# A decoder of four layers: last self attention with padded rotary keys, norms behind products in two column parts

### What is the reference?

```python
x = x + L0_attn(norm(x)); x = x + L0_xattn(norm(x), ctx); x = x + L0_ffn(norm(x))
x = x + L1_attn(norm(x)); x = x + L1_xattn(norm(x), ctx); x = x + L1_ffn(norm(x))
x = x + L2_attn(norm(x)); x = x + L2_xattn(norm(x), ctx); x = x + L2_ffn(norm(x))
x = x + L3_attn(norm(x)); x = x + L3_xattn(norm(x), ctx); x = x + L3_ffn(norm(x))

def L3_attn(x):                                  # NH, HD, RD = 16, 128, 64
    kv_c = x @ W_kvd + b_kvd                     # 128 latents
    keys_c, values = heads(kv_c @ W_ku + b_ku), heads(kv_c @ W_vu + b_vu)
    keys_r = rope(heads(kv_c @ W_kr + b_kr))     # 64 a head
    q_c = x @ W_qd + b_qd                        # 384 latents
    queries_c, queries_r = heads(q_c @ W_qu + b_qu), rope(heads(q_c @ W_qr + b_qr))
    scores = (queries_c . keys_c + queries_r . keys_r) / sqrt(192)
    probs = softmax(causal(scores))
    return concat(probs @ values) @ W_o + b_o
```

### What was edited?

In the last self attention the rotary keys of a pair of heads are stored with zeros in the other head's 64 partitions, so that one product over 128 partitions and 224 columns makes the rotary scores of two heads; one mask of 448 columns serves a quad, and quads hold consecutive heads. Latents come in a bank each and are handed on one at a time. The turns lie between the two halves of the keys, values come last, scores are made a quad at a time ahead of the first turns, and output products lie between the values' products. At seven norms (and at the end of the kernel) the product before is made in two parts of 256 columns in two banks, and added and measured a part at a time; the other norms take their statistics in two instructions. In the cross attention of the third layer the temporary of the rotary queries lies in PSUM, and the zeros are set by VectorE and not by GpSimd.

```diff
+HALVES = (slice(0, D // 2), slice(D // 2, D))
...
+def row_stats(dve, g, n, ready):
+
+    dve.bn_stats(g.six[:, n, :], g.x[:, 0, HALVES[n]]).then_inc(ready, 1)
+
+
+def add_rows(dve, g, banks, y, x_done, stats=None):
+
+    for n, cols in enumerate(HALVES):
+        x = g.x[:, 0, cols]
+        dve.wait_ge(y, n + 1)
+        dve.tensor_tensor(x, x, banks[n][0:S, cols], ALU.add).then_inc(x_done, 1)
+        if stats:
+            dve.wait_ge(x_done, n + 1)
+            row_stats(dve, g, n, stats)
...
+def halves_matmul(pe, banks, lhsT, rhs, done, chunks=DC):
+
+    for n, cols in enumerate(HALVES):
+        rows_matmul(pe, banks[n][0:S, cols], lhsT, rhs[:, :, cols], chunks).then_inc(done, 1)
...
     def vector(dve):      # l2_xattn
+        for b in range(2):
+            rows = slice(R * (1 - b), R * (1 - b) + R)
+            ins = dve.memset(qrZ[rows, :, b, :], 0.0)
+        ins.then_inc(s["zeroed"], 1)
...
-            tmp = qrot[:, hs, :]
+            tmp = bank[1][0:S, 256 * n:256 * n + 256].rearrange("p (h e) -> p h e", e=R2)
...
     def vector(dve):      # l3_attn
+        for n in range(2):
+            dve.wait_ge(s["rot_turned"], 2 * n + 1)
+            for b in range(2):
+                rows = slice(R * b, R * b + R)
+                ins = dve.tensor_copy(krZ[rows, 4 * n:4 * n + 4, b, :], quad(KEY_TURNS[n])[rows])
+            ins.then_inc(s["kr_in"], 1)
...
     def tensor(pe):       # l3_attn
-        rows_matmul(pe, bank[1][:, 0:S], wkvd, xnT)
+        rows_matmul(pe, bank[LATENTS[0]][:, 0:S], wkvd, xnT).then_inc(s["lat"], 1)
         for c in range(QK):
-            ins = rows_matmul(pe, bank[1][:, (1 + c) * S:(2 + c) * S], wqd[:, :, c * P:(c + 1) * P], xnT)
-        ins.then_inc(s["lat"], 1)
+            rows_matmul(pe, bank[LATENTS[1 + c]][:, 0:S], wqd[:, :, c * P:(c + 1) * P], xnT).then_inc(s["lat"], 1)
...
-        for pair in range(2):
-            pe.wait_ge(s["values_in"], 2 * pair + 2)
             for k in range(4):
-                for n in (2 * pair, 2 * pair + 1):
-                    hd = heads_of[n][k]
-                    out = bank[FIRST[n]][0:S, k * S:(k + 1) * S]
-                    rows = slice(R * (hd % 2), R * (hd % 2) + R)
-                    pe.matmul(out, g.ident16[0:S, 0:S], g.early16[:], start=True, stop=False)
-                    pe.matmul(out, qT[:, hd, :], kT[:, hd, :], start=False, stop=False)
-                    ins = pe.matmul(out, qrT[rows, hd // 2, :], krT[rows, hd // 2, :], start=False, stop=True)
+        def scores(n):
+            pe.wait_ge(s["kr_in"], n // 2 + 1)
+            pe.wait_ge(s["qr_in"], n // 2 + 1)
+            out = bank[FIRST[n]][0:S, 0:4 * S]
+            pe.matmul(out, g.ident16[0:S, 0:S], early, start=True, stop=False)
+            for k in range(4):
+                pe.matmul(out[:, k * S:(k + 1) * S], qT[:, 4 * n + k, :], kT[:, 4 * n + k, :], start=False, stop=False)
+            for k in range(2):
+                ins = pe.matmul(out[:, 2 * k * S:(2 * k + 2) * S], qrT[:, 2 * n + k, :],
+                                krZ[:, 2 * n + k, :, :].rearrange("p b t -> p (b t)"), start=False, stop=k == 1)
             ins.then_inc(s["scores"], 1)
...
-        turn(0)
-        for n in range(1, QUADS):
-            turn(n)
-            heads(n - 1)
-        heads(QUADS - 1)
+        scores(0)
+        scores(1)
+        scores(2)
+        turn(0)
+        scores(3)
+        turn(1)
+        heads(0)
+        turn(2)
+        heads(1)
         pe.wait_ge(g.weight_in["l3a_wo"], g.weight_all["l3a_wo"])
+        output(0)
+        turn(3)
+        heads(2)
+        output(1)
+        heads(3)
+        output(2)
+        output(3)
```

More of the change, by code:

```diff
@@ L397, in vector @@
         dve.wait_ge(s["x_done"], 1)
-        row_stats(dve, g, 0, s["stats"])
-        dve.wait_ge(s["stats"], 1)
+        for n in range(2):
+            row_stats(dve, g, n, s["stats"])
+        dve.wait_ge(s["stats"], 2)
     def gpsimd(pool):
@@ L1020, in vector @@
         next(ternary)
[L1021 to L1025, removed]
+        add_rows(dve, g, Y, s["y"], s["x_done"], s["stats"])
+        dve.wait_ge(s["stats"], 2)
     def gpsimd(pool):
@@ L1458, in vector @@
         link(dve.tensor_scalar(hm[:, 1:2], hm[:, 1:2], hm[:, 3:4], 127.0, ALU.mult, ALU.mult))
-        for n in HALVES:
+        for n in INNER:
             cols = slice(n * I // 2, (n + 1) * I // 2)
@@ L1463, in vector @@
         link(dve.tensor_scalar(hm[:, 4:5], hm[:, 0:1], mean[0:S, 2:3], 1.0 / 127, ALU.mult, ALU.mult))
[L1464 to L1468, removed]
+        add_scaled_rows(dve, g, Y, hm[:, 4:5], s["y"], s["x_done"], s["stats"])
     def gpsimd(pool):
@@ L1493, in tensor @@
             rows_matmul(pe, bank[2 * f + 1][0:S, :], qT, tern_up[:, :, cols]).then_inc(s["up"], 1)
-        for k, n in enumerate(HALVES):
+        for k, n in enumerate(INNER):
             chunks = range(n * IC // 2, (n + 1) * IC // 2)
@@ L1500, in tensor @@
             ins.then_inc(s["h_turned"], 1)
[L1501 to L1509, removed]
+        for at, cols in enumerate(HALVES):
+            for k, n in enumerate(INNER):
+                chunks = range(n * IC // 2, (n + 1) * IC // 2)
+                pe.wait_ge(tern_sems["tern"], (3 * PARTS - 2, 3 * PARTS)[k])
+                pe.wait_ge(s["hT"], k + 1)
+                for c in chunks:
+                    ins = pe.matmul(Y[at][0:S, cols], hT[:, c, :], tern_down[:, c, cols], start=k == 0 and c == chunks.start,
+                                    stop=k == 1 and c == chunks.stop - 1)
+            ins.then_inc(s["y"], 1)
     def scalar(act, ternary):
@@ L1938, in gpsimd @@
         inv_root(pool, g, g.rstd[:, :, 0], s["rstd"])
[L1939 to L1943, removed]
         pool.wait_ge(g.factor_in[0], 16)
@@ L2026, in output @@
             pe.wait_ge(s["oT"], n + 1)
-            for hd in range(4 * n, 4 * n + 4):
-                ins = pe.matmul(Y[0:S, :], oT[:, hd, :], wo[:, hd, :], start=hd == 0, stop=hd == H - 1)
-            return ins
+            for at, cols in enumerate(HALVES):
+                for hd in range(4 * n, 4 * n + 4):
+                    ins = pe.matmul(Y[at][0:S, cols], oT[:, hd, :], wo[:, hd, cols], start=hd == 0, stop=hd == H - 1)
+                if n == QUADS - 1:
+                    ins.then_inc(s["y"], 1)
         for j in range(STAGES):
@@ L2123, in vector @@
         link(dve.tensor_tensor(x, x, bias[:], ALU.add))
[L2124 to L2127, removed]
+        add_scaled_rows(dve, g, Y, RANK ** -0.5, s["y"], s["x_done"], s["stats"])
     def gpsimd(pool):
@@ L2239, in l3_attn @@
     FIRST, SECOND = (6, 7, 0, 1), (2, 3, 4, 5)
-    heads_of = [[8 * (n // 2) + n % 2 + 2 * k for k in range(4)] for n in range(QUADS)]
+    Y = bank[SECOND[0]], bank[SECOND[1]]
+    LATENTS = (1, 6, 7, 0)
+    KEY_TURNS, QUERY_TURNS = (FIRST[0], FIRST[2]), (FIRST[1], FIRST[3])
     def quad(n):
@@ L2253, in vector @@
         x = g.x[:, 0, :]
+        for b in range(2):
+            rows = slice(R * (1 - b), R * (1 - b) + R)
+            ins = dve.memset(krZ[rows, :, b, :], 0.0)
+        ins.then_inc(s["zeroed"], 1)
         half = [S, H, R2]
@@ L2270, in vector @@
             dve.wait_ge(s["rot_done"], j + 1)
+        dve.wait_ge(s["bo_in"], 16)
+        link(dve.tensor_tensor(x, x, bo[:], ALU.add))
+        for n in range(2):
+            dve.wait_ge(s["rot_turned"], 2 * n + 1)
+            for b in range(2):
+                rows = slice(R * b, R * b + R)
+                ins = dve.tensor_copy(krZ[rows, 4 * n:4 * n + 4, b, :], quad(KEY_TURNS[n])[rows])
+            ins.then_inc(s["kr_in"], 1)
         for n in range(QUADS):
@@ L2273, in vector @@
             dve.wait_ge(s["values"], n + 1)
-            dve.tensor_tensor(v[:, cols], bank[FIRST[n]][0:S, :], bvu[:, cols], ALU.add).then_inc(s["values_in"], 1)
-        dve.wait_ge(s["bo_in"], 16)
-        link(dve.tensor_tensor(x, x, bo[:], ALU.add))
+            dve.tensor_tensor(v[:, cols], bank[SECOND[n]][0:S, :], bvu[:, cols], ALU.add).then_inc(s["values_in"], 1)
         def maxima(n):
             hs = slice(4 * n, 4 * n + 4)
-            dve.wait_ge(s["scores"], n // 2 + 1)
+            dve.wait_ge(s["scores"], n + 1)
             link(dve.tensor_reduce(mx[:, hs], quad(FIRST[n])[0:S], AXX, ALU.max, negate=True))
@@ L2331, in tensor @@
         pe.wait_ge(g.weight_in["l3a_wku"], g.weight_all["l3a_wku"])
[L2332 to L2346, removed]
+        def keys(pair):
+            pe.wait_ge(s["rot_read"], pair + 1)
+            for hd in range(8 * pair, 8 * pair + 8):
+                ins = pe.matmul(bank[SECOND[hd // 4]][:, (hd % 4) * S:(hd % 4 + 1) * S], wku[:, hd * HD:(hd + 1) * HD], lat[:, 0, :],
+                                start=True, stop=True)
+                if hd % 4 == 3:
+                    ins.then_inc(s["keys"], 1)
@@ L2347, in tensor @@
+        keys(0)
+        for n in range(2):
+            for j, at in enumerate((KEY_TURNS[n], QUERY_TURNS[n])):
+                pe.wait_ge(s["rot_done"], j + 1)
```

(89 more changed lines are left out.)

80 lines of the change are left out of this document (35 added, 45 removed).

### What does the profiler show before the change?

One profiled execution on the slowest core, in us unless ns is written; L12 is line 12 of the kernel. 1 busy time (PEld: TensorE's weight loads), 2 busy tenths in 40 slices (PEclk: granted clock), 3 DMA queues, 4 the chain that ended last, 5 costly groups with the idle time before them and its releaser, 6 DMA issues. The chain is left out here.

```text
span 619.5 us, 6833 instructions; the slowest of 8 cores (611.5 to 619.5 us)
## 1 busy us (share of the span) xinstructions
PE 512.9 (83%) x2514; PEld 314.7 (51%) x2514; DVE 358.8 (58%) x689; ACT 282.6 (46%) x443; POOL 116.3 (19%) x53
## 2 busy tenths in 40 slices
PE   1895995999989899899506798894999889999895
PEld 0352442444449547468203446464677359675652
DVE  5969999989625459974387446448550234230114
ACT  3818590777667328589487104111673014132110
POOL 0533004600000036044313000159500000000000
PEclk9999997999998887757557576676999999759998
DMA  8651000003005099402300889485830595800000
GB/s 242 231 196 52 5 1 1 6 1 139 1 1 188 24 313 341 170 0 72 86 0 0 292 214 328 147 326 211 244 82 0 165 342 195 299 1 1 0 1 15
DMA packets 12690, 76.39 MB, mean 123 GB/s; under 512 B 4369, under 2 KB 5129, under 8 KB 8016
## 3 DMA queue, kind: packets, MB, share of 16 engines
q1 hardware_dynamic: 12240, 75.83, 37.8%
q10 hardware_dynamic: 416, 0.12, 0.1%
HBM read 75.51 MB, written 0.43 MB: 123 GB/s over the span
## 5 line engine op out<-in xcount | busy, mean ns | idle before, releaser
L116 POOL TENSOR_TENSOR row_rstd<-row_rstd,const_mhalf 112x1 f32<-112x1 f32 x12 | 6.6, 549 | 344.4 <-DVE row_rstd L124 344.4
L790 PE MATMUL psum<-weights,l0f_ident 128*128 128x512 bf16 x225 | 55.6, 397 | 12.6 <-DVE weights L639 12.6
L639 DVE TENSOR_SCALAR weights<-weights 128x1024 bf16<-128x1024 bf16 (+1 forms) x115 | 46.7, 469 | 2.7 <-PE psum L790 2.2
L869 ACT ACTIVATE l0f_signs<-weights,l0f_threshold 128x1024 bf16<-128x1024 bf16 (+1 forms) x45 | 45.6, 1101 | 0.7 <-PE psum L783 0.7
L790 PEld LDWEIGHTS psum<-weights,l0f_ident 128*128 128x128 bf16 x225 | 22.5, 101 | 42.2 <-DVE weights L639 15.9
L869 ACT ACTIVATE weights<-weights,l0f_threshold 128x1024 bf16<-128x1024 bf16 x40 | 42.5, 1152 | 3.0 <-POOL weights L584 3.0
L584 POOL TENSOR_TENSOR weights<-weights,l0f_rscale 128x1024 bf16<-128x1024 bf16 (+1 forms) x16 | 33.6, 2120 | 31.5 <-DVE l0f_rscale L662 31.5
L783 PE MATMUL psum<-l0f_signs,l0f_half_step 128*128 128x512 bf16 x85 | 22.6, 407 | 13.2 <-ACT l0f_signs L869 13.1
L1948 POOL TENSOR_TENSOR weights<-weights 128x2048 f32<-128x2048 f32 x7 | 31.9, 4559 | 7.1 <-DMA weights<-in_l2f_factors 6.6
L579 ACT COPY weights<-psum 128x512 bf16<-128x512 bf16 x33 | 25.7, 856 | 10.4 <-PE psum L568 10.4
L1302 ACT ACTIVATE weights<-weights,round_bias,l1t_rmean 128x2048 f32<-128x2048 f32 x12 | 24.5, 2086 | 7.3 <-DVE l1t_rmean L1317 7.3
(11 more groups left out here) (486 smaller groups left out, 1078.7 us busy)
## 6 DMA issues: line engine op xcount, KB each, us to landing
weights<-in_l2f_factors SPq DMA_DIRECT2D x8, 1024.0 KB, 6.6
weights<-in_l1f_gate SPq DMA_DIRECT2D x1, 4096.0 KB, 18.5
weights<-in_l1f_up SPq DMA_DIRECT2D x1, 4096.0 KB, 30.2
weights<-in_l1f_down SPq DMA_DIRECT2D x1, 4096.0 KB, 24.8
weights<-in_l2x_wo SPq DMA_DIRECT2D x1, 4096.0 KB, 29.9
weights<-in_l3a_wo SPq DMA_DIRECT2D x1, 4096.0 KB, 21.9
weights<-in_l0a_w SPq DMA_DIRECT2D x1, 3104.0 KB, 17.8
weights<-in_l2a_w SPq DMA_DIRECT2D x1, 3072.0 KB, 11.2
```

What stands on the lines that cost most here:

```text
L639: dve.tensor_scalar(step[made % SLOTS][:, 0:width_of(q)].rearrange("p (k e) -> p k e", e=BLOCK), raw_blocks[:, blocks_of(q), :], least[k], ...
L790: ins = pe.matmul(code_sum[q % 2][:, c:c + 512], ident16[:], step[made % SLOTS][:, c:c + 512], start=False, stop=last)
L869: act.activation(sign[made % SIGN_SLOTS][:, 0:width_of(q)], raw_blocks[:, blocks_of(q), :].rearrange("p k e -> p (k e)"), ACT.Sign, bias=t ...
```

### What were the times without the change?

| | |
|---|---|
| Runs | 620.5, 625.54, 643.76 us (median 625.54) |
| The profiled execution: time, span | 621.25 us, 619.5 us (cores 611.5 to 619.5) |
| TensorE busy | 512.9 us, 83% |
| VectorE, ScalarE, GpSimd busy | 58%, 46%, 19% |
| Last self attention, from its norm's statistics to those of the next | 496.6 to 577.2 us of the span |

### Did it help?

Change in run time: -5.9%.

| | before | after |
|---|---|---|
| Runs, us | 620.5, 625.11, 625.54, 643.76 | 585.01, 587.01, 596.76, 597.19 |
| Median of all, us | 625.33 | 591.88 |
| Ratio after to before | | 0.9406, 95% interval 0.9228 to 0.9583 |
| Profiled execution, slowest core's span, us | 619.5 | 595.0 |
| Core 5 of the same executions, us | 613.7 | 579.9 |

The account below looks back on a forecast made before the run. TensorE was taken to set the time in the last self attention, mostly at its lower clock. Savings of 13 + 1.2 + 3.5 = 17.7 us, from 619.5 profiled and 620.5 undisturbed, gave 603 us, range 594 to 612.

Parts of the forecast that it names:

- The forecast of 17.7 us in all: Whole kernel: 13 for the last self attention, 1.2 for latents handed over singly, 3.5 for norms.
- 14 for the first: Last self attention: 13 us from scores, softmax and outputs, plus 1.2 from latents handed over singly.
- The rotary products in PSUM and the memsets lie off the path: 0: Third layer's cross attention: rotary products in PSUM and memsets on VectorE save nothing, 0 us.
- Larger and fewer score products, and softmax and output products beside them: Last self attention: all four quads' scores take 7.7 us instead of about 20; softmax and outputs run between them.
- 13 + 1.2 forecast: Last self attention: 13 us from shorter scores and overlapped outputs, 1.2 more from latents handed over singly.
- The count from the first score to the last output: Last self attention: 7.7 scores, 3.5 to 4 stalls and turns, 13.75 outputs, about 3 turns and heads: 28 us, not 43.8.
- a low clock that did not return: Last self attention: part may still run at TensorE's low clock, so only 13 us were taken as saved.
- the latents' wait of 1.24 us: Last self attention, ahead of the scores: latents handed over singly save 1.2 us.
- 3.5 us were forecast: Norms: seven in parts save 3.8 us, the last add 0.3; four whole products' statistics give 0.6 back.
- The strongest way to be slower: Last self attention: short, gapped products hold TensorE at low clock through outputs, ending near 627 us; slower 0.04.

### Why the prediction of 603 us was wrong

**The main cause of the outcome.** The changed kernel took 591.88 us in the median of four runs and 585.01 in the lowest, where 603 was forecast from a lowest run of 620.5. Two stages gave 33 us, read on one core. The last self attention gave 20 (80.2 to 60.7 us): its scores take 7.5 us instead of 20, because they are fewer and larger products and because the clock no longer falls during them, and the output products no longer wait for all heads. The cross attention of the third layer gave 13 (87.2 to 73.7): VectorE no longer waits inside its rotary instructions for GpSimd's sums. The forecast of 17.7 us in all had 14 for the first and nothing for the second.

**"The rotary products in PSUM and the memsets lie off the path: 0".** This is the step that failed, by 13 us. The step said that moving the temporary of the rotary queries from SBUF to PSUM, and the zeroing of the padded queries from GpSimd to VectorE, would change nothing. It was written without asking what the other engines did at that time. In the kernel before, an addition of 256 columns with all operands in SBUF took 3.8 to 4.0 us while GpSimd summed the factors (three of the four), and 0.42 beside nothing; TensorE waited 7.1 us for the last one and then worked at a granted clock of 0.66 (5.50 instead of 3.74 us). With the temporary back in SBUF alone the kernel took 589.66 us, with GpSimd's sums also held until the rotary work was done 583.87, on the same chip: the contention is shown, and the place of the operand is not the cost. The temporary alone cost this stage 5 to 9 us on four cores and at most 0.3 on the other four.

The rest is how late the rows come, and the clock behind them. GpSimd's memsets stretched the scaling of the rows from 0.55 to 1.15 us, and the add and the statistics of 512 columns made them another 0.5 later. TensorE's idle time just ahead of the rows' turns, and what its products behind them then took, go together. With 1.51 us of idle time, in the kernel before, they took 3.1 us longer on all eight cores; with 1.00, the memsets alone put back, 1.4 us longer on four of eight; with 0.91, all products, adds and statistics alone whole again, 3.1 us longer on two of eight; with 0.40, in the kernel after and five variants of it, on none of 48. (That is one profiled execution each, in three sets of runs: a relation seen, not a cause shown.) So these 3.1 us belong to no single part of the change: neither part put back alone brings the clock down on every core. The memsets alone cost the stage 0.6 to 2.8 us.

The parts also depend on each other: a later start of the rotary work meets more of the sums, so the kernel before paid more than the single experiments add up to. Memsets and temporary were not put back together, so that the parts make up the whole 13 is argued from the traces and not shown by a run. The Trainium skill, SBUF — State Buffer, section "Who interferes with whom", says that a VectorE instruction with two SBUF inputs contends with a GpSimd instruction that reads SBUF, and that one with at most one such input does not, outside the modes that take both of VectorE's port pairs. The traces agree for the additions: 3.83 us with both inputs in SBUF, 0.42 with one in PSUM, beside the same sums.

**The last self attention.** Larger and fewer score products, and softmax and output products beside them, were the mechanism forecast, and it was right; the term was undersized: 13 + 1.2 forecast and a share of the norms, 19.5 to 20 measured. The count from the first score to the last output was 28 us, and 26.7 came, where the kernel before took 43.8. I then kept back 3 of the 15.8 it gave, for a low clock that did not return: the granted clock was 1.00 from 500 to 530 us on all cores but 2 and 3, which had 0.81. The start came 2.3 us earlier and not 1.2, on the chains of before's core 7 and after's core 0 (norm's statistics to first score 35.35 and 33.08 us): the latents' wait of 1.24 us went as forecast, and the 0.78 ahead of the scores, which the forecast left out, went too. By parts, each put back alone: the small score products cost 5.6 us by their length, the old order behind the values 1.5 to 4. The stage as before costs 11 to 12 on cores that keep 2.4 GHz (74.4 to 75.6 us, against 62.9 to 63.7 with the new stage and whole products on the same chip) and 7 to 8 more where it falls to 1.2.

**The clock.** What lets it fall in the scores is open. In the kernel before it fell to the lower level there on six of eight cores, with TensorE recorded busy (0.51 on core 5 from 529.0 to 549.5 us); with the old stage put back alone, on three of eight. The same small products in the new order did not bring it down on any. So the form alone is not the cause; the old order ahead of the scores, in which TensorE waits for ScalarE's copies, was in the two kernels where it fell, but was not tried by itself. The Trainium skill, TensorE: Matmul & The Clock Gate, section "Why this matters for your kernels", warns of long idle gaps between bursts. The trace agrees behind the wait of 7.1 us in the cross attention, where the granted clock was 0.66. In the kernel before the wait ahead of the scores is 0.78 us, on cores that fell and on cores that did not, so it does not tell them apart; behind the norm of the cross attention the clock did fall on more cores the longer TensorE had idled, as told above.

**The norms.** 3.5 us were forecast; with all products and adds whole again the five stages that can be compared were 2.4 us longer, by estimate 3 to 3.5 for all: right in size. The forecast left out the clock behind the later rows, 3.1 us on two of eight cores.

**The strongest way to be slower**, TensorE at the low clock through the outputs, did not occur: the granted clock was 1.00 in the window of the outputs.

### What carries over to other kernels?

Before a change of where an operand lies is put down as free, list what GpSimd does in that stretch and look at VectorE's rows by duration: one operation of one shape that takes 0.42 us here and 3.9 there is waiting inside itself, and no idle time will show it. Then either give VectorE an operand in PSUM or hold GpSimd's long work until the short work is done. And when a clock differs between cores that run the same code, compare those cores first: that gives the price of the clock without a run.

### What did the runs show of the hardware?

- While GpSimd ran additions of 2048 columns of 4.6 us back to back, VectorE instructions of 0.42 us with all operands in SBUF mostly took 3.8 to 4.7 us each, and in the kernel before on core 5 each of them ended 0.3 us behind the end of one of GpSimd's. Those with an operand in PSUM, between them, took 0.41 to 0.42. GpSimd's own took the same with and without them (mean 4.56 and 4.54 us).
- Two memsets of 64 x 896 on GpSimd (1.90 us) stretched a scaling of 112 x 512 on VectorE from 0.55 to 1.15 us.
- The same code in one execution kept 2.4 GHz on some cores and fell to 1.2 on others (granted clock 1.00 and 0.51 in the scores), 71.9 and 72.5 against 80.2 to 80.9 us for one stage.
- Behind one norm, products that took 5.4 us took 8.5 on eight of eight cores after 1.51 us of idle time of TensorE, on two of eight after 0.91, and on none of 48 after 0.40; after 1.00 they took 6.8 on four of eight.
- A stretch of the queries' products ran at a granted clock of 0.85, one product in 0.308 us, where the same code in the kernel after had 1.00 and 0.275.
